# Three PSUM banks instead of two for the first 56 exponential tiles of a cross attention

**Profile.** The page is one execution under the profiler, slowest core; times in us unless marked ns, Lnnn a source line. Parts: engine busy times, 40 slices in busy tenths (PEclk is TensorE's granted clock), DMA queues, the critical chain, the costliest instruction groups (busy, mean ns, idle before and its releaser), DMA issues.

```text
span 395.3 us, 4790 instructions; the slowest of 8 cores (388.6 to 395.8 us)
## 1 busy us (share of the span) xinstructions
PE 306.4 (77%) x1592; PEld 176.3 (45%) x1592; DVE 250.8 (63%) x417; ACT 182.5 (46%) x345; POOL 202.3 (51%) x195
## 2 busy tenths in 40 slices
PE   0248995776679775928989898989998899898991
PEld 0125884563457553514535433232332333764860
DVE  1399443241786995777797657685884020597985
ACT  1445332141755464621013657675775688524310
POOL 8355534333675876993022645484912233255672
PEclk9999898896669997795566869896999899999998
DMA  7950996769366554762044532563577601000002
GB/s 165 283 205 1 244 250 165 187 160 314 80 167 183 146 170 106 193 160 65 0 161 115 165 119 84 143 195 103 157 201 240 198 30 30 28 2 0 29 0 80
DMA packets 38919, 52.63 MB, mean 133 GB/s; under 512 B 7489, under 2 KB 20993, under 8 KB 38605
## 3 DMA queue, kind: packets, MB, share of 16 engines
q1 hardware_dynamic: 34063, 43.52, 39.2%
q10 hardware_dynamic: 4832, 8.82, 8.3%
HBM read 32.00 MB, written 7.57 MB: 100 GB/s over the span
## 4 chain that ended last, share of the span: by engine, by line
PE 35%; DVE 21%; DMA 12%; POOL 8%; SPq 8%; ACT 7%; issue 7%; ACTq 1%; POOLq 0%; DVEq 0%
PE bank L1191 6%; PE bank L1223 6%; PE bank L1233 5%; PE bank L95 4%; PE bank L1629 4%; PE bank L97 3%; PE bank L96 3%; SPq L1541 3%; ACT xa_prob L1086 3%; POOL fw_raw L1431 3%; DMA sa_lora_raw_a<-lora_a 3%; DMA sa_kst<-sa_part_kl 2%; DVE xa_mneg L1273 2%; DMA inv<-xa_sums 2%; DMA xa_craw<-c 2%
## 5 line engine op out<-in xcount | busy, mean ns | idle before, releaser
L1273 DVE TENSOR_REDUCE xa_mneg<-bank 128x1 f32<-128x512 f32 x128 | 80.4, 679 | 17.1 <-PE bank L1233 17.0
L1086 ACT ACTIVATE xa_prob<-bank 128x512 f32<-128x512 f32 x128 | 69.3, 605 | 28.3 <-PE bank L1223 27.0
L1431 POOL TENSOR_TENSOR fw_raw<-fw_raw,fw_mag 128x512 f32<-128x512 f32 x40 | 47.9, 1198 | 35.7 <-DVE fw_mag L1444 35.7
L1223 PE MATMUL bank<-xa_qst,xa_kst 64*128 64x512 f32 x128 | 47.5, 525 | 10.8 <-ACT xa_prob L1086 9.6
L1233 PE MATMUL bank<-xa_kst,xa_qst 63*128 63x512 f32 x128 | 51.7, 544 | 3.1 <-DVE xa_mneg L1273 2.2
L1223 PEld LDWEIGHTS bank<-xa_qst,xa_kst 64*128 64x128 f32 x128 | 18.5, 196 | 56.7 <-ACT xa_prob L1086 44.3
L1191 PE MATMUL bank<-xa_prob,xa_v 128*32 128x512 f32 x256 | 38.7, 680 | 0.0
L606 DVE TENSOR_REDUCE sa_mneg<-bank 128x2 f32<-128x512 f32 x32 | 21.5, 680 | 21.0 <-PE bank L545 21.0
L415 ACT ACTIVATE sa_prob<-bank 128x512 f32<-128x512 f32 x32 | 18.9, 594 | 32.7 <-PE bank L534 29.9
L1565 POOL TENSOR_TENSOR ff_total<-ff_prod,ff_mag 128x512 f32<-128x512 bf16 x16 | 23.4, 1461 | 19.9 <-DVE ff_mag L1658 19.9
L1233 PEld LDWEIGHTS bank<-xa_kst,xa_qst 63*128 63x128 f32 x128 | 24.2, 229 | 19.0 <-DVE xa_mneg L1273 15.9
(11 more groups left out here) (184 smaller groups left out, 603.2 us busy)
## 6 DMA issues: line engine op xcount, KB each, us to landing
fw_raw<-wg ACTq DMA_DIRECT2D x32, 256.0 KB, 4.6
wg_rounded<-fw_mag SPq DMA_DIRECT2D x32, 128.0 KB, 3.0
ff_wg<-wg_rounded SPq DMA_DIRECT2D x32, 128.0 KB, 3.5
xa_kst<-xa_part_k SPq DMA_DIRECT2D x24, 128.0 KB, 3.0
xa_qst<-xa_part_q SPq DMA_DIRECT2D x24, 128.0 KB, 2.9
sa_qst<-sa_part_qh SPq DMA_DIRECT2D x8, 256.0 KB, 4.5
sa_kst<-sa_part_kh SPq DMA_DIRECT2D x8, 256.0 KB, 5.8
fw_raw<-wo SPq DMA_DIRECT2D x8, 256.0 KB, 3.5
```

What stands on the lines that cost most here:

```text
L1086: act.activation(prob[place[e]][:, :], banks[eb[e]][:, :], ACT.Exp, scale=X_SCALE)\
L1223: pe.matmul(banks[eb[e]][:, :], kst[u % 3][rows_of, head // 2, t * P:(t + 1) * P], qst[u % 3][rows_of, head // 2, :], start=True, stop=Tru ...
L1273: dve.tensor_reduce(mneg[:, u % 2, column:column + 1], banks[mb[m]][:, :], AX.X, ALU.max, negate=True).then_inc(s_mfree, 1)
L1431: pool.tensor_tensor(raw[:, :], raw[:, :], fmag[i % MADE][:, :], ALU.add).then_inc(s_fs, 1)
```

**Starting point.**

- time, median of 3 runs: 401.57 us (401.39 to 405.34)
- the profiled execution's own time: 397.94 us
- its span, slowest core (all cores 388.6 to 395.8): 395.8 us
- TensorE busy, by the page: 306.4 us, 77%
- VectorE busy: 250.8 us, 63%
- ScalarE busy: 182.5 us, 46%
- GpSimd busy: 202.3 us, 51%
- granted TensorE clock, cores: 0.853 to 0.882

**Reference program.**

```python
def xattn(x, c, Wq, bq, Wk, bk, Wv, bv, Wo, bo):   # x, c: (16, 256, 512); 16 heads of 16 channels
    q, k, v = Wq @ x + bq, Wk @ c + bk, Wv @ c + bv   # each to (16, 16 heads, 16, 512)
    scores = einsum('bhkt,bhks->bhts', q, k) * 0.25
    p = softmax(scores, axis=-1)
    return Wo @ einsum('bhts,bhks->bhkt', p, v) + bo
x = layernorm(x + selfattn(x)); x = layernorm(x + xattn(x, ctx, ...)); x = layernorm(x + ffn(x))
```

**Modification.**

`in_turn(count, few, more, begin)` gives tile n the bank `few[n % len(few)]` while n is below `begin`, and `more[n % len(more)]` from there. S is 32 and U is 4. Tile 2, 5, 8 and so on now use bank 0 from the start; the banks from tile 56 on are as before.

```diff
     mb, mb_before = in_turn(len(m_order), (3, 4), (3, 4, 1), 0)
-    eb, eb_before = in_turn(S * U, (5, 6), (5, 6, 0), S + 3 * S // 4)
+    eb, eb_before = in_turn(S * U, (5, 6, 0), (5, 6, 0), 0)
```

**Outcome.** Change in run time: -1.6%.

| | before | after |
|---|---|---|
| time, median of 4 runs each | 403.22 us (401.39 to 405.34) | 394.76 us (393.61 to 395.60) |
| ratio | | 0.9843, 95% interval 0.9800 to 0.9885 |
| profiled execution: its time, slowest span | 397.94, 395.8 us | 393.61, 391.8 us |
| spans of the cores | 388.6 to 395.8 us | 379.8 to 391.8 us |
| granted TensorE clock, cores | 0.853 to 0.882 | 0.868 to 0.884 |

What follows compares the result with a forecast made beforehand. The prediction took the hand-over between engines, with TensorE nearly full, as the bound. Of 4.1 us idleness, half to two thirds stays as gain: 401.6 - 2.3 = 399.3 us, range 395.5 to 402.5.

Steps and rivals of the forecast that it cites:

- The main cause: Cross attention's exponential tiles: with a third bank, score product n waits for exponential n-3, not n-2, removing most of the wait.
- what TensorE really has to win: TensorE's idle time, 2.98 us in 39 us (7.6%), as the gain available in the cross attention's exponential tiles.
- The scaling: The 56 tiles concerned, at 0.96 us each, take about 54 us and hold 4.1 us of TensorE idleness.
- a danger: TensorE, packed more densely, gets a lower clock: 0.97 to 0.80 adds 3.1 us, giving 404.7 us; slower by over 1%: 0.10.
- VectorE is the next to pace the slots: In the exponential tiles VectorE, busy 12.53 of 16.00 us, paces the slots next.
- the den transfer and GpSimd limit the gain: The chain of waits also runs through a 4.23 us den transfer and GpSimd's multiplication, which a third bank leaves alone.

**Why the prediction was right in direction and too small in size.**

- **The main cause holds.** The forecast said that a score product could start once the exponential three tiles back had read its bank, and not two, and that this takes most of the wait away. The wait of the weight loads for exponentials, from 209 to 263 us, went from 15.8 to 8.1 us. With the same three banks but the old wait the kernel took 401.76 us against 402.76 us beside it (ratio 0.9987), and 56 tiles took 62.8 us as before; with the early release they take 53.3 us. The earlier release is the cause of the 1.6%, and not which bank is used.

- **The step that failed is the size of what can be won.** The forecast took TensorE's idle time by the busy records as "what TensorE really has to win": 2.98 us in 39 us, scaled to 4.1 us, of which 2.3 us were to stay; the gain is 9.5 us at tile 56 and 6.6 us at the end of the stage. The scaling was short too: it gave each of the 56 tiles the 0.96 us of the mean of all 128, but they took 62.8 us, 1.12 us each. Over the first 56 tiles, on the mean of the cores, time less busy time went from 62.75 - 56.06 = 6.7 us to 53.25 - 50.31 = 2.9 us, a fall of 3.8 us. So there were 6.7 us of idleness and not 4.1, and a little over half of them went, which is the share that was forecast. The other 5.8 us came out of the busy time itself, with the same 257 instructions or so. Two things make busy time that is not work. First, a busy record holds the product's tail: in a back-to-back run of the projections (kernel before, core 0; start us, us, what), products start 0.22 to 0.24 us apart while each record is 0.39 to 0.40 us long:

```profile
243.25 0.40 PE L95 MATMUL bank<-xa_xh,xa_wqh 128*128 128x512 f32 x1
243.49 0.39 PE L96 MATMUL bank<-xa_xh,xa_wql 128*128 128x512 f32 x1
```

  So the last product ahead of a wait looks busy some 0.16 us longer than it would have kept the next one from starting (an estimate from these rows). Second, the clock.

- **The clock was in the forecast only as a danger, and worked the other way.** It was to fall if TensorE was packed more densely. It rose: over the first 56 tiles 0.82 to 0.93 before (core by core), 0.93 to 0.96 after. The danger showed only behind them: from tile 56 to tile 79 the clock was 0.82 on the mean of the cores, against 0.87 before. From 6 to 48 us after its first score product, every core of the changed kernel had clock 1.00, and every core of the kernel before less, 0.84 to 0.96. Core 0 of the kernel before, in that stretch and in 4 us of it, then core 0 of the kernel after, in the same stretch and in three windows of 4 us at about the same distance from its first tile:

```profile
215.90:257.90 42.00, 37.67 (x176) 15.83 (x177) 28.67 (x53) 28.74 (x57) 23.66 (x21) 0.88 0.50 140
252.00:256.00 4.00, 3.86 (x14) 1.21 (x14) 2.10 (x4) 2.19 (x6) 1.01 (x1) 0.50 0.97 198
```

```profile
207.80:249.80 42.00, 39.93 (x214) 18.20 (x213) 34.76 (x64) 33.58 (x68) 26.82 (x24) 1.00 0.57 167
236.00:240.00 4.00, 3.94 (x27) 1.26 (x26) 3.63 (x8) 3.44 (x8) 2.29 (x2) 1.00 0.50 126
240.00:244.00 4.00, 3.95 (x20) 2.13 (x24) 3.18 (x7) 3.73 (x8) 0.26 (x1) 1.00 0.89 210
244.00:248.00 4.00, 3.90 (x25) 1.11 (x17) 4.00 (x7) 3.07 (x7) 4.00 (x4) 1.00 0.96 277
```

  With two banks the clock of this core went from 2.4 to 1.2 GHz (0.50) 29 and 39 us into the stage; with three it stayed at 2.4 GHz there. While it is low, TensorE is busy 3.86 of 4.00 us and does 14 instructions, against 20 to 27 in the full-clock windows after. That the earlier release raised the clock is shown by the kernel with three banks and the old wait, which had 0.86 over its first 56 tiles, as before. The Trainium skill, in "TensorE: Matmul & The Clock Gate", section "A second HAM failure mode: psum-queue depth-cycling", tells of a kernel whose short idle times between groups of matmuls, while it cycles through PSUM banks, let the clock swing between its two levels; the trace agrees, as the kernel that waited more for its banks had the clock at 0.86 and the other at 0.95, on the mean of the cores over the first 56 tiles.

- **How much is the wait and how much the clock.** Pairs with equal clock tell. Core 4 before and core 0 after both ran their first 56 tiles at 0.93:

```profile
203.40:262.90 59.50, 52.70 (x257) 23.00 (x256) 45.03 (x80) 41.60 (x81) 32.30 (x28) 0.93 0.53 153
```

```profile
201.80:255.80 54.00, 50.94 (x257) 23.51 (x257) 43.28 (x78) 40.14 (x80) 32.24 (x28) 0.93 0.57 165
```

  That is 5.5 us without any help of the clock, or 4.9 us counted to the 57th product. The two parts of the stretch add up to nearly the same. For the first 32 tiles, a core of the kernel with three banks and the old wait took 36.1 us at clock 0.94, against 33.5 to 33.7 us at 0.93 to 0.94 with the early release, both with a low clock in the first 5 us alone: 2.5 us. For tiles 32 to 55, cores with two banks took 22.0 us at full clock, against 19.4 to 20.3 us with three: about 2.3 us. So of the 9.0 us by the 57th product about 5 us are the wait, and the rest, about 4 us, is the clock that the shorter waits kept up. The split is read from cores that happened to agree in clock; no run held the clock fixed.

- **Idle time is no ceiling for the gain, and the waits are only a loose one.** The forecast quoted 15.8 us of waiting for exponentials and then set it aside for the smaller idle time. In the same two cores the loads' waits are, before and after (who waited for whom, us, times, longest):

```profile
PEld bank L1223 <- ACT xa_prob L1086: 21.8, 29, 1.2
...
PEld bank L1233 <- DVE xa_mneg L1273: 0.9, 3, 0.5
```

```profile
PEld bank L1223 <- ACT xa_prob L1086: 8.6, 12, 0.8
PEld bank L1233 <- DVE xa_mneg L1273: 6.8, 18, 0.8
```

  22.7 us became 15.4 us, a fall of 7.3 us, where the 56 tiles became 5.5 us shorter; the idle time of the same two cores fell from 59.50 - 52.70 = 6.8 us to 54.00 - 50.94 = 3.1 us, by 3.7 us. One is 1.8 us too much and the other 1.8 us too little, so neither is the gain. The Trainium skill says in "Perfetto Trace Analysis", section "Identifying the Most-Contended Engine", that the share of time in which matmuls are busy is a bad measure of how close TensorE is to its limit, because they are pipelined, and points to the weight loads' share among others. The trace agrees: TensorE was busy 56.06 of 62.75 us by the records, which leaves 6.7 us, and 9.5 us were to be had; the weight loads were busy 23.00 of 59.50 us in the rows above.

- **That VectorE is the next to pace the slots was right.** The 6.8 us above are TensorE's waits for its maxima, 0.9 us before. Putting the maxima's product ahead of the score product, with two banks, only moved the wait from one to the other and took 404.07 us (ratio 1.0067).

- **That the den transfer and GpSimd limit the gain is shown in one place only.** The den transfer brings the reciprocals of the softmax sums to GpSimd, which multiplies by them. With three banks the wait for it takes nothing off the first 56 tiles (53.3 us with it, 53.2 us without). In tiles 57 to 64, where the changed kernel loses 2.6 us of its lead, it does: GpSimd, which must wait for the transfer in order, holds up the rounding of weights on ScalarE and VectorE, and they the maxima. With that wait left out, and the division of the first three units with it, tiles 57 to 64 took 7.4 us instead of 10.7 us, the lead shrank by 0.9 us there, and the whole kernel took 390.75 us (ratio 0.9763). With two banks for tiles 32 to 55 alone there was no such loss, and that kernel kept 4.3 of its 4.6 us. But the two-bank kernel pays for the same wait: over the whole stage, leaving it out gave 4.0 us with two banks and 4.5 us with three, and the third bank was worth 7.1 us without the wait and 6.6 us with it. These two lie within the spread of the cores, so the wait moves where the gain is lost, and that it makes the gain smaller is not shown. The lower clock from tile 56 to tile 79, 0.82 against 0.87, may be a part of what is lost there, as without the wait it was 0.95; no run tells the two apart.

**What to carry to other kernels.**

When matmuls wait for an engine that empties their bank, do not take TensorE's idle time for the most that one more bank can give: of 9.5 us only 3.8 us showed as idle here. The waits of the weight loads, 22.7 us, bound it from above, but part of what one releaser gives up the next can take over, as the maxima did. Look at the granted clock of the stretch too, since short waits that repeat can cost the clock as well as themselves. Then look for what runs beside the stage with a duration of its own, and measure its cost in the kernel before as well: a wait that holds up the faster kernel may cost the slower one as much. And to tell the depth of a buffer from its place, keep the new banks and put the old wait back, as was done here.

**What the runs showed of the hardware.**

Busy time alone did not announce every fall of the clock. On core 0 of the kernel before, the clock fell for 3.4 us at 239.1 us, after 4 us in which TensorE was busy 3.20 us by its records, and for 6.8 us at 249.3 us, after 6.8 us at full clock with 6.14 us busy. On core 0 of the kernel after, windows of 4 us between 212 and 248 us were busy 3.43 to 4.00 us, and the clock stayed full. And cores of one execution, with the same program, parted: with two banks for tiles 32 to 55 four cores passed the first 56 tiles at clock 0.96 in 56.0 us, the other four at 0.84 to 0.91 in 57.9 to 61.4 us. A mean over 8 cores hides this; comparing single cores of like clock told the two shares apart.
